# Selective scan on one Trainium2 core: two of eight time blocks formed by matmuls with a diagonal of B, one product in 32 on VectorE

## The chip, the cores and the metric

The kernel runs on one core of a Trainium2 chip. The metric is the device time of one execution in microseconds (us). Times per stage and per instruction come from one profiled execution.

The engines are TensorE (PE, with PEld for its weight loads), VectorE (DVE), ScalarE (ACT), GpSimd (POOL) and SyncE (SP), which here only issues DMAs.

## The reference, cut to what matters

The program is a decoder block: a Mamba mixer, a cross attention and a mixture of experts. The change touches the mixer alone. There, with 512 channels d, 64 states n, 1024 time steps and 2 batches:

```python
x_dbl = u @ W_xproj
Bm = x_dbl[..., DT_RANK:DT_RANK + D_STATE]
Cm = x_dbl[..., DT_RANK + D_STATE:]
delta = jax.nn.softplus(dt_r @ W_dt + b_dt)
A = -jnp.exp(A_log)

def step(h, inputs):
    d_t, B_t, C_t, u_t = inputs
    dA = jnp.exp(d_t[:, :, None] * A)
    h = h * dA + (d_t * u_t)[:, :, None] * B_t[:, None, :]
    y_t = jnp.einsum('bdn,bn->bd', h, C_t)
    return (h, y_t)
```

## The kernel before, in words

`stage_mixer_in` makes all that the scan reads: `u`, `delta`, `duT` (delta times u, transposed: time on the partitions, in eight blocks of 128), the columns `B` (time on the partitions) and the rows `C_dram` (in DRAM). Its work is a chain over TensorE, ScalarE, VectorE and GpSimd: projections, the convolution `u` on VectorE (lines 509 to 515), a softplus made of several passes (lines 456 to 472 and 541 to 548). On SP's queue stand the stores of the gates `sz` (line 337) and of `C` (line 341). `take_C(1)` on VectorE (line 527) waits until the first store of `C` has landed, because both use one buffer.

`stage_scan` runs 256 steps: 4 quarters (2 batches times 2 halves of the channels) of 64 states. A quarter is 4 turns of 16 steps. A step is one state n and has two tiles of 128 channels by 1024 time steps. Each tile i goes through five engines' work:

- ScalarE forms `inT` (line 680): `duT` times a column of `B`, 7 of the 8 time blocks of a step, 128x256 each. VectorE forms the eighth (line 791). ScalarE also makes the two `decay` tiles of a step, exp(delta times A) (line 686).
- TensorE transposes the 8 blocks of a tile into `inp` in PSUM (line 703), three tiles ahead of the sum below.
- VectorE runs the scan over time of `decay` and `inp` (line 798) into `state`.
- GpSimd multiplies `state` by `C_all`, the row of C of that state on all partitions (line 883), into `prod`.
- TensorE adds `prod`, transposed, into `yT` (line 711).

There are 2 buffers of `inT`, 2 of `inp`, 4 each of `decay`, `state`, `prod` and `C_all`. Every engine takes its work in the order of the code, and semaphores carry the order between them. SP loads one row of C, broadcast to 128 partitions, per step, when GpSimd is done with the buffer (lines 651 to 653). Every eight steps VectorE copies the next eight columns of `B` and of the rates into `B_now` and `rates_now` (`columns`, lines 781 and 782). Between quarters VectorE also takes `yT` (line 805), adds the skip term (line 814) and multiplies by the gates (line 822).

## Time and profile before

| | us |
|---|---|
| median of 3 runs | 1877.05 (1873.87 to 1883.76) |
| the profiled execution | 1875.16 |
| its span, first instruction to last | 1873.3 |
| the mixer's first stage, until the first scan | 179.7 |
| the scan, first to last | 1276.2 |
| what follows (output projection, attention, experts) | 417.4 |

The profiled execution lies within the runs. Its span is all of it but 1.9 us.

How to read the profile: it gives for each engine the time in which it was busy; instructions of one engine can overlap by some tenths of a us, so a mean duration is longer than the distance from one start to the next. Where the text needs what an instruction takes of its engine, it uses the distance between starts.

### The profile page before, as it was taken

Reading aid. Unit: us, or ns where it says so; the run is one execution under the profiler, and the core shown is the slowest. Engines: PE = TensorE matmul, PEld = TensorE weight load, DVE = VectorE, ACT = ScalarE, POOL = GpSimd, SP = SyncE. Lnnn points to the kernel's source line nnn. Section 1 sums busy time; section 2 is a strip of 40 time slices with the busy share of each in tenths; the row PEclk is TensorE's granted clock in tenths of the full one; section 3 lists DMA queues with packets and bytes.
Section 4 is the critical chain, followed back from the end, with each engine's and each line's share of the span. In section 5 each row is a group of like instructions: output and inputs, shape, how many; then the busy total and the mean of one; then the engine's idle time right before and its main releaser. Section 6 shows DMA issues by size and latency. Waiting matters only on the chain. (4 is left out here: it accounts for less than half of the span.)

```text
span 1873.3 us, 31368 instructions
## 1 busy us (share of the span) xinstructions
PE 1517.1 (81%) x10436; PEld 1256.8 (67%) x10436; DVE 1582.7 (84%) x1540; ACT 1453.7 (78%) x2638; POOL 1357.8 (72%) x617
## 2 busy tenths in 40 slices
PE   7977777777778888777888877788887869998897
PEld 3434777777677777766777777777777756777584
DVE  6676999999999999989999999999999535554357
ACT  3656999999989999989999999999999023232242
POOL 0144999999889999978999998999999102220633
PEclk9977999999999999989999999999999889997999
DMA  3002333323322333332233332233333346000464
GB/s 120 10 6 105 113 111 104 112 103 112 121 94 104 111 112 111 106 120 89 105 113 112 107 125 95 102 113 106 108 112 113 135 123 202 0 1 1 155 192 138
DMA packets 84001, 192.87 MB, mean 103 GB/s; under 512 B 9043, under 2 KB 46127, under 8 KB 83647
## 3 DMA queue, kind: packets, MB, share of 16 engines
q1 hardware_dynamic: 80831, 183.13, 28.4%
q0 software_dynamic: 3072, 8.39, 1.5%
q8 instruction: 66, 1.08, 0.2%
q14 instruction: 32, 0.26, 0.0%
HBM read 165.90 MB, written 25.59 MB: 102 GB/s over the span
## 5 line engine op out<-in xcount | busy, mean ns | idle before, releaser
L883 POOL TENSOR_TENSOR prod<-x,C_all 128x1024 f32<-128x1024 f32 x512 | 1218.3, 2395 | 72.8 <-DVE x L798 50.0
L798 DVE TENSOR_TENSOR_SCAN x<-decay,inp 128x1024 f32<-128x1024 f32 x512 | 1149.5, 2270 | 15.1 <-ACT decay L686 5.3
L703 PE MATMUL inp<-ident,inT 128*128 128x128 f32 x4096 | 558.6, 280 | 260.1 <-DVE x L798 129.5
L680 ACT ACTIVATE inT<-duT,B_now 128x256 f32<-128x256 f32 x1792 | 740.4, 495 | 16.5 <-PE inp L703 16.5
L703 PEld LDWEIGHTS inp<-ident,inT 128*128 128x128 f32 x4096 | 450.9, 143 | 353.8 <-ACT inT L680 160.5
L686 ACT ACTIVATE decay<-delta,rates_now 128x1024 f32<-128x1024 f32 x512 | 557.8, 1137 | 10.9 <-DVE x L798 10.9
L711 PE MATMUL yT<-ident,prod 128*128 128x128 f32 x4096 | 538.4, 275 | 2.5 <-POOL prod L883 2.5
L711 PEld LDWEIGHTS yT<-ident,prod 128*128 128x128 f32 x4096 | 469.9, 143 | 5.6 <-POOL prod L883 3.4
L1055 POOL TENSOR_TENSOR p<-p,den 128x1232 f32<-128x1232 f32 x16 | 36.0, 2249 | 119.4 <-DVE den L1019 119.4
L791 DVE TENSOR_SCALAR inT<-duT,B_now 128x256 f32<-128x256 f32 x256 | 116.4, 455 | 0.2 <-PE inp L703 0.2
L479 POOL TENSOR_TENSOR delta<-pos,delta 128x1024 f32<-128x1024 f32 x8 | 18.8, 2353 | 126.0 <-DVE delta L547 126.0
L1071 PE MATMUL s_ps<-G,xT 128*128 128x385 f32 (+1 forms) x192 | 72.2, 527 | 0.9 <-ACT xT L956 0.9
L1093 PE MATMUL o_ps<-vo_in,pT 128*128 128x256 f32 (+1 forms) x320 | 71.8, 379 | 0.0
L1236 POOL DMA_INDIRECT delta<-eo_dram,slot x32 | 31.0, 969 | 55.7 <-DMA eo_dram<-eo 46.6
L969 ACT ACTIVATE pT<-pT_ps 128x512 f32<-128x512 f32 (+1 forms) x48 | 21.9, 489 | 60.3 <-PE pT_ps L1083 59.6
L1093 PEld LDWEIGHTS o_ps<-vo_in,pT 128*128 128x128 f32 (+1 forms) x320 | 59.6, 190 | 7.4
L380 PE MATMUL mm<-xnT,w_in 128*128 128x512 f32 x128 | 60.3, 631 | 1.7 <-ACT xnT L417 1.7
L1229 POOL DMA_INDIRECT xs_dram<-x,slot x32 | 31.2, 976 | 37.7 <-DVE slot L1347 28.3
L1051 POOL MEMSET zero<- 128x256 f32 x1 | 0.3, 311 | 79.6 <-POOLq L62 79.6
L1071 PEld LDWEIGHTS s_ps<-G,xT 128*128 128x128 f32 x192 | 36.5, 197 | 29.0 <-issue 14.6
L1013 DVE SCALAR_TENSOR_TENSOR p<-s_ps,upper 128x385 f32<-128x385 f32 (+1 forms) x48 | 27.8, 584 | 30.0 <-PE s_ps L1071 29.9
L956 ACT ACTIVATE xT<-xT_ps 128x256 f32<-128x256 f32 x16 | 6.2, 386 | 58.5 <-PE xT_ps L1062 58.5
(181 smaller groups left out, 1180.5 us busy)
## 6 DMA issues: line engine op xcount, KB each, us to landing
C_all<-C_dram SPq DMA_DIRECT2D x256, 512.0 KB, 3.6
xs_dram<-zero SPq DMA_DIRECT2D x2, 2944.0 KB, 17.0
eo_dram<-eo SPq DMA_DIRECT2D x46, 128.0 KB, 2.0
xs<-xs_dram SPq DMA_DIRECT2D x22, 256.0 KB, 3.1
sz_dram<-sz SPq DMA_DIRECT2D x8, 512.0 KB, 2.6
sz_q<-sz_dram SPq DMA_DIRECT2D x4, 1024.0 KB, 6.6
vo_dram<-vo SPq DMA_DIRECT2D x2, 1232.0 KB
vo_in<-vo_dram SPq DMA_DIRECT2D x2, 1152.0 KB
```

What stands on the lines that cost most here:

```text
L380: last = nc.tensor.matmul(o[:, cols], w_in[:, k, j * P:(j + 1) * P], xnT[:, k, cols], start=(k == 0), stop=(k == KD - 1))
L680: last = nc.scalar.activation(inT[n % N_T][:, c, :], chunks(quarter)[:, c, :], ACT.Identity, scale=B_now[s][:, c, col:col + 1])
L686: nc.scalar.activation(decay[i % N_DECAY][:], mem["delta"][:, at.b, at.half * QM + k, :], ACT.Exp, scale=rates_now[s][:, k, col:col + 1]). ...
L703: last = nc.tensor.transpose(inp[i % N_IN][:, c * P:(c + 1) * P], inT[n % N_T][:, c, k * P:(k + 1) * P], mem["ident"][:])
L711: last = nc.tensor.matmul(yT[:, c, k * P:(k + 1) * P], prod[i % N_PROD][:, c * P:(c + 1) * P], mem["ident"][:], start=False, stop=False, i ...
L791: last = nc.vector.tensor_scalar(inT[n % N_T][:, c, :], chunks(quarter)[:, c, :], B_now[s % 2][:, c, col:col + 1], None, ALU.mult)
L798: nc.vector.tensor_tensor_scan(state[i % N_STATE][:], decay[i % N_DECAY][:], inp[i % N_IN][:], 0.0, ALU.mult, ALU.add).then_inc(scan_done, 1)
L883: nc.gpsimd.tensor_tensor(prod[i % N_PROD][:], state[i % N_STATE][:], C_all[n % N_C][:], ALU.mult).then_inc(prod_done, 1)
L1055: nc.gpsimd.tensor_tensor(p[s][:], p[s][:], den[s][:].unsqueeze(2).broadcast_to([P, H, S2]), ALU.mult).then_inc(p_done, 1)
L1071: last = nc.tensor.matmul(s_ps[g][:, 0:(h1 - h0) * S2], xT[s % 2][:, k, :], mem["G"][:, batch(s), k, h0 * S2:h1 * S2], start=(k == 0), sto ...
L1093: last = nc.tensor.matmul(o_ps[s % 2][:], pT[0:w, c, :], vo[0:w, batch(s), c, :], start=(c == 0), stop=(c == HJ_CHUNKS - 1))
L1229: nc.gpsimd.indirect_dma_start(mem[f"xs_dram{b}"], bass.IndirectOffsetOnAxis(ap=slot[b][:, k, i:i + 1], axis=0), x[:, b * BB + i, :], None ...
```

## The change

- **Diagonals of B.** For the last two of the eight time blocks nothing is formed on ScalarE or VectorE any more. TensorE multiplies the block of `duT` itself (as weights) by a 128x128 matrix that has the column of B on its diagonal (`B_diag`), which gives the transposed product in one matmul. ScalarE forms 6 blocks a step, and VectorE none.
- **Where the diagonals come from.** A DRAM tensor `diag_dram` per batch holds for each of 64 states 128 rows of 256 numbers. It is first filled with zeros, 8 MB per batch, by two DMAs that ScalarE issues. Then the values of B are written on the diagonals by DMAs of single 4-byte elements on SP's queue: for batch 0 by 32 DMAs of 512 elements in the mixer's first stage, for batch 1 by one DMA of 256 elements per step in the first quarter of the scan. SP loads one `B_diag` of 128 KB per step.
- **Columns.** `B_now` and `rates_now` are loaded by two DMAs every eight steps instead of VectorE's copies (except the first eight).
- **One product in 32.** Tile 17 of each turn's 32 is multiplied by C on VectorE, after the scan of tile 18; GpSimd skips it.
- **Late loads.** `skip`, `cx`, `mask` and `w_out` are loaded after the first quarter instead of ahead of the scan.

The core of the diff:

```diff
+def diagonal(states):
+    at = states.rearrange("n (p x) -> p n x", x=DIAG * P + 1)[:, :, 0:DIAG * P]
+    return at.rearrange("p n (c t) -> p c n t", t=P)[:, :, :, 0]
@@ stage_mixer_in, SP, between the stores of sz and of C
                 if b == 0:
+                    emptied(sp, ("B", 0, 0))
+                    sp.wait_ge(mem["diag_cleared"], 16 * NB)
+                    for n in range(0, NS, DIAG_STATES[0]):
+                        states = slice(n, n + DIAG_STATES[0])
+                        for c in range(DIAG):
+                            sp.dma_start(diagonal(mem["diag_dram"][0][states, :])[:, c, :], mem["B"][:, BB - DIAG + c, states],
+                                         allow_slow_non_contiguous=True).then_inc(mem["diag_out"], 16)
                     for c in range(NB):
@@ stage_mixer_in, ScalarE
+            def clear(b):
+                rows = mem["diag_dram"][b][:, 0:P * DIAG * P].rearrange("n (p x) -> p n x", p=P)
+                nc.scalar.dma_start(rows, zeros.unsqueeze(1).broadcast_to([P, NS, DIAG * P])).then_inc(mem["diag_cleared"], 16)
@@ stage_scan
-    ACT_CH = BB - 1
+    ACT_CH = BB - DIAG
+    DVE_PRODS = (17,)
@@ SP, one step
+                    sp.dma_start(B_diag[n % N_C][:], block_rows).then_inc(row_in[n % N_C], 16)
+                    if quarter == 0:
+                        sp.dma_start(diagonal(mem["diag_dram"][1][state_n, :]), mem["B"][:, BB - DIAG:BB, bass.ds(QD * NS + turn * BODY + n, 1)],
+                                     allow_slow_non_contiguous=True).then_inc(mem["diag_out"], 16)
...
+                    sp.dma_start(C_all[n % N_C][:], row.broadcast_to([P, L])).then_inc(row_in[n % N_C], 16)
@@ TensorE, one tile
-                for c in range(BB):
-                    last = nc.tensor.transpose(inp[i % N_IN][:, c * P:(c + 1) * P], inT[n % N_T][:, c, k * P:(k + 1) * P], mem["ident"][:])
+                for c in range(ACT_CH):
+                    nc.tensor.transpose(inp[i % N_IN][:, c * P:(c + 1) * P], inT[n % N_T][:, c, k * P:(k + 1) * P], mem["ident"][:])
+                if k == 0:
+                    pe.wait_ge(row_in[n % N_C], at.row_loads + (n // N_C + 1) * ROW_LOADS)
+                for c in range(ACT_CH, BB):
+                    last = nc.tensor.matmul(inp[i % N_IN][:, c * P:(c + 1) * P], chunks(quarter)[:, c, k * P:(k + 1) * P], B_diag[n % N_C][:, c - ACT_CH, :],
+                                            start=True, stop=True)
@@ VectorE
                     scan(at, i)
-                    if k == 0 and (not end or n + STEP_AHEAD < BODY):
-                        dve.wait_ge(in_full, at.tiles + QM * n + QM + IN_FREE)
-                        form(at, n + STEP_AHEAD)
+                    if i - 1 in DVE_PRODS:
+                        multiply(at, i - 1)
```

On ScalarE, in the mixer's first stage, between the normalized input's copies (`xnT`) and the copies of the projections (`xi`), the order before was:

```order
6 L441 ACTIVATE sd<-mv,eps 128x8 [waits mean_done]
7 L424 ACTIVATE xi<-mm 128x1024 [waits mm_full,zeroed]
...
13 L417 ACTIVATE xnT<-tp,vectors 128x512 [waits xnT_full] x4
14 L435 ACTIVATE u<-u 128x1024 [waits conv_step] x4
15 L424 ACTIVATE xi<-mm 128x1024 [waits conv_step,mm_full] x4
```

On the same engine and place it now is (`diag_dram<-duT` is a clear; its zeros lie in a corner of `duT`):

```order
6 L464 ACTIVATE sd<-mv,eps 128x8 [waits mean_done]
7 L447 DMA diag_dram<-duT 128x64x256
8 L442 ACTIVATE xi<-mm 128x1024 [waits mm_full,zeroed]
...
14 L435 ACTIVATE xnT<-tp,vectors 128x512 [waits xnT_full] x4
15 L447 DMA diag_dram<-duT 128x64x256
16 L458 ACTIVATE u<-u 128x1024 [waits conv_step] x4
17 L442 ACTIVATE xi<-mm 128x1024 [waits conv_step,mm_full] x4
```

Two DMA issues of 128x64x256 elements stand now in front of work that TensorE and VectorE wait for.

On VectorE, in the first turn of the scan, the order before was (`x` is the buffer in which `state` lies; SCALAR_TENSOR_TENSOR at line 798 is the scan):

```order
78 L791 TENSOR_SCALAR inT<-duT,B_now 128x256 [waits in_full]
79 L798 SCALAR_TENSOR_TENSOR x<-decay,inp 128x1024 [waits prod_done,decay_done,in_full] x2
80 L791 TENSOR_SCALAR inT<-duT,B_now 128x256 [waits in_full]
81 L798 SCALAR_TENSOR_TENSOR x<-decay,inp 128x1024 [waits prod_done,decay_done,in_full] x2
82 L791 TENSOR_SCALAR inT<-duT,B_now 128x256 [waits in_full]
83 L798 SCALAR_TENSOR_TENSOR x<-decay,inp 128x1024 [waits prod_done,decay_done,in_full]
84 L781 TENSOR_SCALAR B_now<-B 128x64
85 L782 TENSOR_SCALAR rates_now<-rates 128x16
```

There it now is:

```order
75 L849 SCALAR_TENSOR_TENSOR x<-decay,inp 128x1024 [waits prod_done,decay_done,in_full] x19
76 L857 TENSOR_TENSOR prod<-x,C_all 128x1024 [waits summed,row_in0,scan_done]
77 L849 SCALAR_TENSOR_TENSOR x<-decay,inp 128x1024 [waits prod_done,decay_done,in_full] x2
78 L849 SCALAR_TENSOR_TENSOR x<-decay,inp 128x1024 [waits prod_dve,decay_done,in_full]
```

VectorE's 16 small formings and 4 column copies of a turn are gone, and one product of 128x1024 stands behind the 19th scan.

On SP, between two steps of the scan's first quarter, one DMA stood before:

```order
20 L653 ISA [waits prod_done]
21 L653 DMA C_all<-C_dram 128x1024
22 L651 REGISTER_ALU
```

Now there are three, and every eighth step two more:

```order
56 L696 ISA [waits in_full]
57 L696 DMA B_diag0<-diag_dram0 128x256
58 L698 ISA
59 L698 DMA diag_dram1<-B 128x2x1
60 L674 ISA
61 L702 ISA [waits prod_done]
62 L702 DMA C_all0<-C_dram 128x1024
63 L705 ISA
64 L705 DMA B_now1<-B 128x6x8
65 L706 REGISTER_ALU
66 L706 DMA rates_now1<-rates 128x2x8
```

The load of the diagonal and the scattered elements stand ahead of the row of C in the queue.

## Rows read from the trace of the kernel before

**Rows 1.** Stretches of the scan: start:end, length, busy (x count) per engine, PEclk, DMA

```profile
179.70:490.80 311.10, 238.61 (x2030) 221.82 (x2029) 304.53 (x208) 311.10 (x576) 301.95 (x128) 0.99 0.33 116
490.80:580.40 89.60, 70.48 (x544) 62.38 (x542) 85.63 (x58) 81.91 (x152) 76.71 (x32) 0.94 0.26 94
...
811.20:904.10 92.90, 71.78 (x544) 62.96 (x542) 87.82 (x59) 82.25 (x152) 76.74 (x33) 0.93 0.26 91
904.10:1134.90 230.80, 186.47 (x1533) 165.75 (x1534) 230.80 (x158) 230.80 (x426) 227.93 (x97) 1.00 0.33 115
...
sum 1276.20, PE 1008.64 PEld 907.74 DVE 1255.53 ACT 1245.26 POOL 1215.79; mean PE 144.09 PEld 129.68 DVE 179.36 ACT 177.89 POOL 173.68
```

**Rows 2.** Groups of instructions, 904.1 to 1134.9 us: count | busy, mean ns | idle

```profile
L883 POOL TENSOR_TENSOR prod<-x,C_all 128x1024 f32<-128x1024 f32 x97 | 230.3, 2395 | 2.9
L798 DVE TENSOR_TENSOR_SCAN x<-decay,inp 128x1024 f32<-128x1024 f32 x98 | 218.7, 2265 | 0.0
...
L791 DVE TENSOR_SCALAR inT<-duT,B_now 128x256 f32<-128x256 f32 x48 | 23.5, 489 | 0.0
```

**Rows 3.** Timeline of ACT, one step: start, length in us, engine, line, count

```profile
660.81 2.89 ACT L680 ACTIVATE inT<-duT,B_now 128x256 f32<-128x256 f32 x7
663.61 2.17 ACT L686 ACTIVATE decay<-delta,rates_now 128x1024 f32<-128x1024 f32 x2
665.69 2.89 ACT L680 ACTIVATE inT<-duT,B_now 128x256 f32<-128x256 f32 x7
```

**Rows 4.** Timeline of DVE, one step

```profile
1299.91 4.45 DVE L798 TENSOR_TENSOR_SCAN x<-decay,inp 128x1024 f32<-128x1024 f32 x2
1304.29 0.50 DVE L791 TENSOR_SCALAR inT<-duT,B_now 128x256 f32<-128x256 f32 x1
1304.71 4.45 DVE L798 TENSOR_TENSOR_SCAN x<-decay,inp 128x1024 f32<-128x1024 f32 x2
```

**Rows 5.** Durations of single lines: count: ns min/median/max, first and last start

```profile
L883 POOL TENSOR_TENSOR prod<-x,C_all x512: 2343/2381/3257, 182.1 to 1456.1; 128x1024 f32<-128x1024 f32 x171
...
L822 DVE TENSOR_TENSOR u<-u,sz_q x8: 1198/1220/3393, 523.4 to 1470.7; 128x1024 f32<-128x1024 f32 x8
...
L483 POOL TENSOR_TENSOR xn<-delta,u x8: 2342/2364/3212, 89.3 to 164.9; 128x1024 f32<-128x1024 f32 x8
```

**Rows 6.** Timeline of PE: 64 passes of 64 columns; a tile of `inp`, of `yT`

```profile
69.04 7.36 PE L373 MATMUL mm<-w_x,u 128*128 128x64 f32 x64
...
1060.39 1.08 PE L703 MATMUL inp<-ident,inT 128*128 128x128 f32 x8 [0.30 <-ACT inT L680]
1061.30 1.04 PE L711 MATMUL yT<-ident,prod 128*128 128x128 f32 x8
```

**Rows 7.** Timeline of ACT and DVE in the mixer's first stage

```profile
15.90 0.30 ACT L441 ACTIVATE sd<-mv,eps 128x8 f32<-128x8 f32 x1 [1.39 <-DVE mv L498]
...
45.06 3.03 ACT L417 ACTIVATE xnT<-tp,vectors 128x512 f32<-128x512 f32 x4
...
52.94 0.81 DVE L511 TENSOR_SCALAR u<-xi,vectors 128x1024 f32<-128x1024 f32 x1 [12.81 <-ACT xi L424]
...
76.44 1.29 DVE L521 COPY B<-mm 128x512 f32<-128x512 f32 x2 [4.66 <-PE mm L373]
...
132.53 1.22 DVE L528 COPY C_sb<-mm 64x1024 f32<-64x1024 f32 x1 [4.21 <-PE mm L386]
```

**Rows 8.** Issues of two DMAs of zeros (1 KB rows) in the experts' stage

```profile
L949 SPq DMA_DIRECT2D xs_dram<-zero x2: 470/3998/7527, 1551.2 to 1551.7; - x2
```

**Rows 9.** Windows over the same DMAs; the last number is GB/s

```profile
1559.00:1561.00 2.00, 2.00 (x10) 1.25 (x9) 0.86 (x2) 0.08 (x1) 0.00 (x0) 1.00 1.09 388
...
1571.00:1573.00 2.00, 2.00 (x11) 1.77 (x10) 0.70 (x2) 1.29 (x2) 0.00 (x0) 1.00 0.46 159
```

**Rows 10.** The load of a row of C: issue in ns, and landing in us

```profile
L653 SPq DMA_DIRECT2D C_all<-C_dram x256: 332/333/434, 175.3 to 1439.5; - x128
...
DMA to landing us min/median/max: 3.3/3.6/8.4
```

More of the change, by code:

```diff
@@ L448, in _ @@
             copy_x(1)
+            clear(1)
             convolved(0)
@@ L625, in __init__ @@
                 self.b, self.half = divmod(quarter, QD)
+                self.turns = quarter * TURNS + turn
                 self.ends = isinstance(turn, int) and turn == TURNS - 1
@@ L629, in __init__, with product @@
                 self.subs = quarter * (NS // SUB) + turn * (BODY // SUB)
-                self.C_loads = quarter * (NS // N_C * 16) + turn * (BODY // N_C * 16)
+                self.row_loads = quarter * (NS // N_C * ROW_LOADS) + turn * (BODY // N_C * ROW_LOADS)
+        def product(eng, at, i):
+            back, j = divmod(i, TILES)
+            pool_before = sum(1 for t in range(j + 1) if t not in DVE_PRODS)
+            dve_before = j + 1 - pool_before
+            if j in DVE_PRODS:
+                eng.wait_ge(prod_dve, (at.turns + back) * DVE_TURN + dve_before + DVE_PROD_FREE)
+            else:
+                eng.wait_ge(prod_done, (at.turns + back) * POOL_TURN + pool_before + PROD_FREE)
         def chunks(quarter):
@@ L645, in _ @@
             for quarter in range(QUARTERS):
                 b, half = divmod(quarter, QD)
-                with nc.sync.Fori(0, TURNS) as turn:
-                    at = Turn(quarter, turn)
-                    for n in range(BODY):
-                        sp.wait_ge(prod_done, at.tiles + QM * (n - N_C) + QM + PROD_FREE)
-                        row = mem["C_dram"][b, bass.ds(turn * BODY + n, 1), :]
-                        sp.dma_start(C_all[n % N_C][:], row.broadcast_to([P, L])).then_inc(C_in[n % N_C], 16)
+                if half == 0:
+                    sp.wait_ge(mem["diag_out"], 16 * sum(DIAG_DMAS[:b + 1]))
@@ L771, in _ @@
             dve.sem_inc(scan_done, SCAN_FREE)
+            dve.sem_inc(prod_dve, DVE_PROD_FREE)
             nc.vector.memset(zeros[:], 0.0).then_inc(zeros_set, 1)
[L774 to L792 removed]
             def scan(at, i):
@@ L824, in steps @@
             def steps(at, first=False, last=False):
-                end = last and at.quarter == QUARTERS - 1
                 for i in range(TILES):
-                    n, k = divmod(i, QM)
-                    if k == 0 and n % SUB == SUB // 2 and not (end and n > SUB):
-                        columns(at, n // SUB + 1)
                     if first and at.quarter and i == BACK:
```

107 lines of the change are left out of this document (67 added, 40 removed).

## Prediction, made before the changed kernel ran

> **What bounds the kernel now.** I first cut the span into stages, then looked in the longest one for engines with no idle time. The scan takes 1276.2 of 1873.3 us [rows 1], so a tenth of a us per step (256 steps) is worth 26 us. A turn of 16 steps takes 311.1 / 4 = 77.8 us in the first quarter and 230.8 / 3 = 76.9 us in the steady turns of a later one: 4.86 and 4.81 us a step. A turn that follows the end of a quarter takes 89.6 or 92.9 us [rows 1]. In the steady turns three engines are full: in 230.8 us ScalarE and VectorE are busy 230.8 us and GpSimd 227.9 [rows 1]. The reader should see that no single engine is "the" bound:
>
> - ScalarE: 7 formings start 2.80 us before the decays (0.40 each), the two decays 2.08 us before the next forming: 4.88 us a step [rows 3].
> - VectorE: two scans 4.38 us from start to start (2.19 each), then a forming 0.42: 4.80, with the column copies 4.81 [rows 4]. It has no idle time in front of its scans [rows 2].
> - GpSimd: 230.3 us for 97 products, 2.37 each, 4.75 a step [rows 2], with 2.9 us of idle time. Its shortest product takes 2.34 [rows 5].
>
> ScalarE's 4.88 is hidden in later quarters by the lead that it wins at each quarter's end; in the first, which has no such lead, the step is 4.86. TensorE is the one engine with room: 32 passes a step, eight in 0.91 us (0.114 each) [rows 6], are 3.6 us.
>
> So taking work from one engine alone gains next to nothing, and one must ask what each of the three has left.
>
> **The change, part by part, in a steady turn of 16 steps.**
>
> ScalarE loses one forming a step: 6 x 0.40 + 2.08 = 4.48, **71.7 us a turn**.
>
> VectorE loses 16 formings and 4 column copies and gains one product: 32 x 2.19 = 70.1 plus the product. Its nearest row is the gating by `sz`, also 128x1024 with both inputs in SBUF: 1.20 us alone, 3.39 at worst, when it waits behind a product of GpSimd [rows 5]. I take 2.0, since here GpSimd is always in a product and half of one is left on average: **72.1 us** (71.3 to 73.5).
>
> GpSimd does 31 products. Without VectorE's formings nothing short interrupts it any more, so I take the shortest, 2.34: 72.5 us. VectorE's one product blocks it: line 483 took 3.21 instead of 2.36 when it met such an instruction [rows 5], so 0.85 more. Then a cost that no row shows: while VectorE is at its product, the next scan is late. GpSimd can lag behind the scan by less than three products, because a tile's `inp` is made on TensorE only after the sum of the product four tiles back. At the skip GpSimd uses up that lag: it wins 2.3 us by not doing tile 17, VectorE loses 2.0 us, and the two meet with about 0.8 us of waiting for the scan of tile 19. Bounds: 0, if the lag is full, and 2.0. Sum **74.2 us a turn** (73.4 to 75.4), 4.64 a step.
>
> GpSimd is the last of the three, and the turn goes from 76.9 to about 74.2, not to VectorE's 72.1.
>
> The Trainium skill ("SBUF — State Buffer", section "Who interferes with whom") says that a DVE instruction with two SBUF inputs contends with a GpSimd instruction that reads SBUF, that `tensor_scalar` can do so in its two-port mode, and that the loser blocks fully. The trace agrees: the gating took 1.20 or 3.39, and line 483 2.36 or 3.21 [rows 5]. By that rule the removed formings also give GpSimd back its time, which is why 2.34 and not 2.37 stands above; with 2.37 the turn would be 75.1.
>
> TensorE: 4 of the 32 passes a step become matmuls of full f32. Line 373, 32 matmuls with 64 columns each, shows 64 passes in 7.36 us, two passes of 0.115 each [rows 6]. So a diagonal matmul costs at least 0.23 instead of 0.114; 28 x 0.114 + 4 x 0.23 = 4.1 us a step, hidden under 4.64. That cover is 0.5 us a step. Were it gone, by twice the price of a diagonal matmul, TensorE would set the step at 5.0.
>
> The new wait of TensorE for `row_in` ties `inp` to the row of C, and everything behind it on TensorE, the sums too, would wait. The row is issued when the product seven tiles back is done, and TensorE asks for it after the sum four tiles back: three products, 7.0 us. The row lands 3.6 us after issue [rows 10]. With an issue of 0.33 us for each of up to four other DMAs ahead of it, it takes 5 us: hidden. Transfer time is no bound: 128 KB more a step is 0.34 us at the 388 GB/s of [rows 9]. I put this at nothing.
>
> The turns after a quarter's end: 12.7 and 16.0 us above a steady turn, mean 14.4, which is VectorE's taking, skipping and gating and waits around them. None of it is touched: 72.1 + 14.4 = 86.5 us.
>
> Scan: 13 turns x 74.2 = 964.6, three x 86.5 = 259.5, together 1224 us, against 1276: **52 us less**.
>
> **The mixer's first stage.** The two clears are issued by ScalarE and hold it. The row for this: two DMAs of 3.0 MB of zeros in 1 KB rows; the first issue took 0.47 us, the second 7.53 [rows 8]. When it was through, at 1559.2, some 12.7 us of transfer at 388 GB/s were still to come (in the window from 1571 it falls to 159 GB/s, so it ends near 1571.9) [rows 9], 4.9 MB. So the queue takes about 4.9 MB of such rows at once and then holds the issuer. A clear is 8.4 MB: 3.5 MB must leave first, **9 us of hold** each, and 22 us of transfer.
>
> The first clear is issued at 16.2 us [rows 7] and holds ScalarE to about 26. The convolution on VectorE that follows shifts by some 6 us, but had 12.8 us of idle time behind it [rows 7], so I count 0.5 us, for TensorE's slots. The second is issued at 48.1, when the copies of `xnT` end, and VectorE's second convolution, which starts at 52.9, comes 9 us later. It also ends 9 us later; but VectorE then waited 4.7 us for TensorE anyway, before the copy of B at 76.4 [rows 7]. So about **5.5 us** are left on the path (0 if the hold is short, 25 if each clear holds for its whole 22 us).
>
> The scattered elements: 16384 for batch 0, on SP's queue ahead of the first store of `C`. They start when B is there, 76.4 + 1.3 + 5.5 = 83 us [rows 7]; the clears are through by 48.1 + 22 and some start-up, 72. `take_C(1)`, at 132.5 + 5.5 = 138 us [rows 7], waits for that store: 55 us less 3 of landing are free, 3.2 ns an element over all 16 engines. No row shows a 4-byte element written. From below: 32 issues of 0.33 us [rows 10], 11 us. From above, if an element cost a 1 KB row: 1 KB at 388 GB/s is 2.6 ns [rows 9], 43 us, done at 126. Both are hidden, so I count nothing, with little room on the upper side.
>
> The Trainium skill ("DMA: Bandwidth & Descriptors", sections "Specifications" and "Rules for kernel authors") says that transfers under 512 B are done as read-modify-write and that a non-contiguous last dimension becomes one descriptor per element. No run here shows the price of either. It speaks against this part of the change and is the second rival.
>
> The late loads take four issues off SP before the first row of C; now a diagonal comes first, and the first `inp` needs both. I count nothing, 1 us at most either way. Later work (417 us) is untouched.
>
> **Sum.** 1875.2 (the profiled execution) - 52 + 6 = 1829; the median is 1.9 us above that execution, so I say **1830 us**.
>
> **Rivals.**
>
> 1. VectorE or GpSimd run freer: the lag is full at the skip, no product is blocked, the clears hold briefly. 13 x 72.5 + 3 x 84 = 1194, 82 us less, and 2 in the mixer: 1797. For: [rows 5] has 2.34. Against: the two products must meet in SBUF. Chance 0.10.
> 2. The scattered elements are slow: above 3.2 ns each `take_C(1)` waits, and the mixer with it. It is the one mechanism that could end above the time before: the gain of 47 us is used up at 3.2 + 47 / 16.4 = 6.1 ns an element, and with the 0.5% at 6.6 ns, 2.5 times a 1 KB row. Then 1887 or more. Chance that it costs 10 to 40 us (1840 to 1867): 0.10; that it ends slower than before: 0.07.
> 3. A wait takes the place of the gain: rows late at TensorE, or TensorE too slow with full f32 passes between scan and scan, and the step stays at 4.75. 256 x 4.75 + 3 x 14.4 = 1259, 17 us less: 1866 with the mixer. For: [rows 1] has the clock at 0.93 after a quarter. Against: 0.5 us of room a step. Chance 0.13, half of it within 0.5% of before.
> 4. The change doesn't do what it says: if the diagonal matmuls cost far more than 0.23, so that TensorE sets the step at 5.0, the scan takes 256 x 5.0 + 43 = 1323 and the kernel 1930. Chance 0.02.
>
> The forecast has 0.58. The range reaches over rival 3 and most of rival 2 above, and about half of rival 1 below: 1804 to 1868. A measurement of this kernel tells 0.5%, 9 us, from no change. Faster by more than that: 0.58 + 0.10 + 0.10 + 0.06 = 0.84; same 0.07; slower 0.09.
>
> **What would show it.** In the changed profile: steady turns of about 74 us with GpSimd busy above 98% and VectorE idle by 2 to 3 us a turn on the wait for products; ScalarE's step 4.48; eight passes of `inp` with two diagonal blocks in about 1.15 us; ScalarE idle for 9 us after each clear; the copy of C at about 138 us with no wait on a DMA. I am wrong if the steady turn is above 75.5 or below 73, if the first scan starts later than 187 us or before 181, or if TensorE waits for `row_in`.

## The result, and the profile after

| | before | after |
|---|---|---|
| median (us) | 1875.46 (1873.07 to 1883.76) | 1805.43 (1801.06 to 1808.6) |
| profiled execution | 1875.16 | 1808.56 |
| its span | 1873.3 | 1806.8 |
| until the first scan | 179.7 | 185.8 |
| the scan | 1276.2 | 1202.3 |
| what follows | 417.4 | 418.7 |

The ratio is 0.961, with an interval of 0.9573 to 0.9647. The medians of this table are those of the runs in which both kernels stood side by side. The prediction, 1830 us, had the sign and the place of the gain right, but not its size: on the 1877.05 us of the runs of before shown ahead of it, 0.961 is 1803.8 us, just below the range's low end of 1804 (the median of 1805.43 lies just above it). The scan gave 73.9 us, not 52; the mixer cost the 6 us predicted, but, as the runs below show, for another reason.

The stretches of the scan in the changed kernel, which answer to [rows 1]: the first turn, then steady turns by three with a turn after a quarter's end between them (start:end, length, busy time and count of PE, PEld, DVE, ACT and POOL, PEclk, DMA share, GB/s).

```profile
185.80:257.30 71.50, 68.18 (x558) 62.01 (x557) 71.25 (x34) 71.50 (x129) 69.00 (x30) 0.98 0.52 153
257.30:477.60 220.30, 210.04 (x1730) 191.24 (x1730) 218.08 (x100) 218.39 (x388) 220.04 (x94) 1.00 0.51 153
477.60:560.30 82.70, 73.89 (x602) 66.94 (x601) 78.58 (x41) 72.69 (x129) 75.39 (x32) 0.98 0.41 129
560.30:780.60 220.30, 209.91 (x1730) 191.21 (x1729) 218.04 (x101) 217.95 (x385) 220.06 (x94) 1.00 0.47 149
780.60:863.40 82.80, 74.24 (x602) 66.84 (x600) 78.23 (x40) 72.57 (x129) 75.29 (x32) 0.98 0.41 129
863.40:1083.80 220.40, 210.03 (x1730) 191.32 (x1730) 217.80 (x101) 218.02 (x385) 220.15 (x94) 1.00 0.46 149
1083.80:1167.70 83.90, 75.38 (x602) 67.90 (x601) 78.42 (x40) 72.54 (x129) 75.31 (x32) 0.96 0.39 127
1167.70:1388.10 220.40, 209.04 (x1721) 190.26 (x1721) 217.99 (x100) 211.36 (x371) 220.14 (x94) 1.00 0.44 143
```

Twelve steady turns take 881.4 us, 73.4 each. GpSimd is busy for 220.1 of 220.4 us, ScalarE for 218.0 and VectorE for 217.8, so GpSimd alone is full. The others have more room than these numbers say, since a record is longer than what the instruction takes of its engine: by the distance between starts VectorE's work is 32 x 2.18 + 1.2 = 71.0 us a turn, 2.4 below the turn. The first turn takes 71.5, and there VectorE is the full one (71.25) and GpSimd is not: it has not fallen behind the scan yet. The three turns after a quarter take 82.7, 82.8 and 83.9.

The groups of the steady turns from 863.4 to 1083.8 us, which answer to [rows 2] (count, busy us, mean ns, idle before):

```profile
L937 POOL TENSOR_TENSOR prod<-x,C_all 128x1024 f32<-128x1024 f32 x94 | 222.5, 2422 | 0.2
L849 DVE TENSOR_TENSOR_SCAN x<-decay,inp 128x1024 f32<-128x1024 f32 x98 | 219.0, 2273 | 2.6 <-issue 0.6
```

GpSimd's products (L937) have 0.2 us of idle time in three turns. The idle time is now VectorE's, 2.6 us in front of scans.

How long single lines take over the whole kernel, which answers to [rows 5] (count: ns min/median/max, first and last start):

```profile
L937 POOL TENSOR_TENSOR prod<-x,C_all x496: 2351/2388/3359, 188.3 to 1389.9; 128x1024 f32<-128x1024 f32 x166
...
L857 DVE TENSOR_TENSOR prod<-x,C_all x16: 1193/1199/1268, 227.8 to 1358.5; 128x1024 f32<-128x1024 f32 x16
...
L882 DVE TENSOR_TENSOR u<-u,sz_q x8: 1191/1218/1448, 508.7 to 1404.7; 128x1024 f32<-128x1024 f32 x8
```

VectorE's product takes 1.20 us every time, never near 3.4. The reader should look at the skip itself. VectorE's timeline around it, in a steady turn:

```profile
902.88 4.63 DVE L849 TENSOR_TENSOR_SCAN x<-decay,inp 128x1024 f32<-128x1024 f32 x2
907.43 1.20 DVE L857 TENSOR_TENSOR prod<-x,C_all 128x1024 f32<-128x1024 f32 x1
908.55 4.46 DVE L849 TENSOR_TENSOR_SCAN x<-decay,inp 128x1024 f32<-128x1024 f32 x2
```

And GpSimd's:

```profile
907.59 3.28 POOL L937 TENSOR_TENSOR prod<-x,C_all 128x1024 f32<-128x1024 f32 x1
```

GpSimd has skipped tile 17 and its next product reads the state of scan 18, on which VectorE's product follows at once. VectorE starts 0.16 us earlier (907.43 and 907.59) and runs at its full speed; GpSimd, second, takes 3.28 instead of the 2.33 from start to start of its other products. GpSimd starts 0.15 or 0.16 us behind VectorE at all 16 such places. So the pair costs GpSimd 0.95 us, costs VectorE nothing, and in a steady turn there is next to no wait (0.09 us at most in front of that product): a GpSimd turn is 30 x 2.333 + 3.3 = 73.3 us. The Trainium skill ("SBUF — State Buffer", section "Who interferes with whom") has the sentence "Issue order, not op shape, decides who blocks." The trace agrees, with 1.20 against 3.28 here.

One step on ScalarE, which answers to [rows 3], and TensorE's turn for a tile, which answers to [rows 6]:

```profile
902.80 2.51 ACT L745 ACTIVATE inT<-duT,B_now 128x256 f32<-128x256 f32 x6
905.21 2.17 ACT L751 ACTIVATE decay<-delta,rates_now 128x1024 f32<-128x1024 f32 x2
907.47 2.51 ACT L745 ACTIVATE inT<-duT,B_now 128x256 f32<-128x256 f32 x6
```

```profile
907.57 1.09 PE L781 MATMUL yT<-ident,prod 128*128 128x128 f32 x8
908.50 0.82 PE L767 MATMUL inp<-ident,inT 128*128 128x128 f32 x6
909.16 0.61 PE L772 MATMUL inp<-B_diag,duT 128*128 128x128 f32 x4
909.60 1.04 PE L781 MATMUL yT<-ident,prod 128*128 128x128 f32 x8
```

Six formings take 2.41 us of ScalarE to the start of the decays. Two decays take 2.07, if their 2.17 overlap with what follows by 0.1 as the formings do; together 4.48 (it starts the next step after 4.67, having waited). The two diagonal blocks are four passes. At this place TensorE waits for nothing: the sum takes it 0.93 us (907.57 to 908.50) and a tile of `inp` 1.10 (908.50 to 909.60), 2.03 of the 2.33 that a tile has.

### The profile page after: what moved, and what is told of

It reads as the page before. It is cut to its first block and busy times, and to the rows that moved or that the text cites. A ratio compares the mean times of both kernels' runs of the same rounds, so it can differ in the third digit from the quotient of the medians.

```text
span 1806.8 us, 34129 instructions
## 1 busy us (share of the span) xinstructions
PE 1649.4 (91%) x11460; PEld 1379.4 (76%) x11460; DVE 1503.5 (83%) x1239; ACT 1364.0 (75%) x2382; POOL 1319.2 (73%) x601
## 5 line engine op out<-in xcount | busy, mean ns | idle before, releaser
L937 POOL TENSOR_TENSOR prod<-x,C_all 128x1024 f32<-128x1024 f32 x496 | 1179.6, 2433 | 41.8 <-DVE x L849 40.1
L745 ACT ACTIVATE inT<-duT,B_now 128x256 f32<-128x256 f32 x1536 | 640.0, 496 | 30.2 <-PE inp L772 22.9
L781 PE MATMUL yT<-ident,prod 128*128 128x128 f32 x4096 | 552.9, 278 | 43.8 <-POOL prod L937 6.0
L781 PEld LDWEIGHTS yT<-ident,prod 128*128 128x128 f32 x4096 | 451.1, 142 | 105.9 <-POOL prod L937 102.8
L767 PE MATMUL inp<-ident,inT 128*128 128x128 f32 x3072 | 430.9, 277 | 24.9 <-DVE x L849 15.1
L767 PEld LDWEIGHTS inp<-ident,inT 128*128 128x128 f32 x3072 | 344.1, 142 | 62.8 <-DVE x L849 32.6
L772 PE MATMUL inp<-B_diag,duT 128*128 128x128 f32 x2048 | 314.5, 276 | 0.5 <-DMA C_all<-C_dram 0.5
L772 PEld LDWEIGHTS inp<-B_diag,duT 128*128 128x128 f32 x2048 | 270.7, 193 | 0.9 <-DMA C_all<-C_dram 0.9
L1023 ACT ACTIVATE pT<-pT_ps 128x512 f32<-128x512 f32 (+1 forms) x48 | 21.8, 489 | 60.4 <-PE pT_ps L1137 59.5
L398 PEld LDWEIGHTS mm<-xnT,w_in 128*128 128x128 f32 x128 | 26.4, 210 | 36.3 <-issue 33.9
```

Source lines behind the costliest of these rows:

```text
L398: last = nc.tensor.matmul(o[:, cols], w_in[:, k, j * P:(j + 1) * P], xnT[:, k, cols], start=(k == 0), stop=(k == KD - 1))
L745: last = nc.scalar.activation(inT[n % N_T][:, c, :], chunks(quarter)[:, c, :], ACT.Identity, scale=B_now[s][:, c, col:col + 1])
L767: nc.tensor.transpose(inp[i % N_IN][:, c * P:(c + 1) * P], inT[n % N_T][:, c, k * P:(k + 1) * P], mem["ident"][:])
L772: last = nc.tensor.matmul(inp[i % N_IN][:, c * P:(c + 1) * P], chunks(quarter)[:, c, k * P:(k + 1) * P], B_diag[n % N_C][:, c - ACT_CH, :] ...
L781: last = nc.tensor.matmul(yT[:, c, k * P:(k + 1) * P], prod[i % N_PROD][:, c * P:(c + 1) * P], mem["ident"][:], start=False, stop=False, i ...
L937: nc.gpsimd.tensor_tensor(prod[i % N_PROD][:], state[i % N_STATE][:], C_all[n % N_C][:], ALU.mult).then_inc(prod_done, 1)
```

## Experiments

All edits are to the changed kernel. For each, the one row that carries the verdict is the window over its three steady turns before the last quarter's end (columns as above). Ratios are to the kernel before.

### No product on VectorE

```diff
-    DVE_PRODS = (17,)
+    DVE_PRODS = ()
```

> The changed kernel without VectorE's product: GpSimd does all 32 products of a turn. Theory (GpSimd's products set the turn, 2.33 us from start to start in the changed kernel's steady turns): a steady turn goes from 73.4 to 32 x 2.33 = 74.7 us, the turns that VectorE sets (the first, and those after a quarter's end) get about 1.2 us shorter, together some 10 us more than the changed kernel's 1805. Rival (ScalarE or TensorE sets the turn): the steady turn stays at 73.4, and the time is the same or lower.

Measured: 1824.49 us, ratio 0.9722 (0.9696 to 0.9748). A steady turn took 223.9 / 3 = 74.6 us:

```profile
868.30:1092.20 223.90, 210.50 (x1728) 192.28 (x1728) 219.36 (x96) 219.98 (x384) 223.90 (x97) 1.00 0.47 147
```

GpSimd is busy for all of it, with 32 products of 2.333. So the rest of the change (the diagonals, the DMA columns and the late loads) gives 52 us, and the one product another 19, of which 16.2 lie in the scan (1218.5 and 1202.3). With it, GpSimd saves one product of 2.33 and loses 0.95 by the block; 1.4 of that would be left, and 74.6 - 73.4 = 1.2 were found. The steady turn is the 74.7 of the expectation, the total isn't its 1815: the first turn didn't get 1.2 us shorter but longer (72.8 and 71.5), and the turns after a quarter stayed (83.1, 83.1, 84.1, against 82.7, 82.8, 83.9). So VectorE's product costs nothing in those.

### The product one scan earlier

VectorE multiplies tile 17 right after scan 17 instead of after scan 18.

```diff
-                    if i - 1 in DVE_PRODS:
-                        multiply(at, i - 1)
+                    if i in DVE_PRODS:
+                        multiply(at, i)
```

> VectorE multiplies tile 17 right after its own scan instead of after the scan of tile 18. Theory (the product is cheap, 1.19 us, only because it starts when GpSimd has just run dry): now GpSimd has started product 16 some 0.1 us earlier, VectorE waits for it and its product lasts about 3.5 us; scan 18 is 3.4 us late, and GpSimd waits for it: steady turn about 75.7, 1830 in all. Rival (the place does not matter): the product lasts 1.2 us, turn 73.4, 1805.

Measured: 1841.71 us, ratio 0.9819 (0.98 to 0.9838).

```profile
885.10:1112.40 227.30, 211.04 (x1727) 192.49 (x1726) 223.85 (x101) 218.37 (x387) 216.81 (x94) 0.99 0.47 145
```

```profile
L857 DVE TENSOR_TENSOR prod<-x,C_all x16: 2109/3224/3492, 226.1 to 1389.9; 128x1024 f32<-128x1024 f32 x16
```

A turn takes 75.8 us, as expected, and 1.2 more than with no product on VectorE at all. The total is 12 us above the expected 1830. Of the 36.2 us that the scan is longer than the changed kernel's, 29 are in the steady turns, 3 in the first and 4 in those after a quarter. VectorE's product now finds GpSimd in a product, so VectorE is the one that waits: 3.22 us at the median instead of 1.20. The scan of tile 18 is late by that, and GpSimd, which skipped tile 17, waits for it. In the first quarter's last turn:

```profile
451.77 4.75 POOL L937 TENSOR_TENSOR prod<-x,C_all 128x1024 f32<-128x1024 f32 x2
459.87 2.37 POOL L937 TENSOR_TENSOR prod<-x,C_all 128x1024 f32<-128x1024 f32 x1 [3.36 <-DVE x L849]
```

GpSimd is idle for 3.36 us. This is the kind of wait that the prediction put at 0.8 us for the changed kernel. It exists, but in the order with the product one scan earlier. The same product, one scan later, is worth 36 us of the whole.

### Two products a turn

```diff
-    DVE_PRODS = (17,)
+    DVE_PRODS = (9, 25)
```

> VectorE takes two products of 32 (tiles 9 and 25) instead of one (tile 17). Theory: GpSimd needs 30 x 2.33 + 2 x 0.93 = 71.8 us a turn, VectorE 32 x 2.18 + 2 x 1.19 = 72.1 to 72.6, so VectorE becomes the bound by a hair: steady turn 72.6, 12 x 0.8 us less, some 4 us back in the four other turns, 1800. Rival (VectorE's product was hidden by luck of its place, and a second one meets GpSimd badly): the product lasts 2 to 3.4 us and the turn 74 or more, 1812 or more.

```diff
-    DVE_PRODS = (17,)
+    DVE_PRODS = (17, 29)
```

> Two products on VectorE as in the run before, but tiles 17 and 29 instead of 9 and 25. In the earlier run the turn after a quarter's end took 86 to 87 us against 83 with tile 17 alone, though the steady turn fell to 72.2. Theory (there the product of tile 9 stands among VectorE's skip and gating work, all of it in GpSimd's way): with 17 and 29 the steady turn stays at 72.2, and the turn after a quarter's end goes back to about 83.5: 10 us less than with 9 and 25, 1790. Rival (any second product costs VectorE more in that turn): 1799 again. If 12 tiles between the products are too few for GpSimd, the steady turn is above 72.5.

The first gave 1799.49 us, ratio 0.9593 (0.9577 to 0.9609), the second 1794.17, 0.9549 (0.9518 to 0.958). Three steady turns, and a turn after a quarter, of the first:

```profile
859.90:1076.50 216.60, 209.28 (x1731) 190.05 (x1728) 216.53 (x104) 215.81 (x385) 216.10 (x91) 1.00 0.48 152
```

```profile
772.80:859.90 87.10, 76.26 (x603) 69.62 (x601) 82.00 (x41) 72.36 (x129) 72.15 (x31) 0.94 0.38 122
```

And of the second:

```profile
861.90:1080.10 218.20, 209.23 (x1728) 190.07 (x1728) 217.55 (x104) 216.50 (x385) 216.11 (x91) 1.00 0.47 151
```

```profile
779.10:861.90 82.80, 73.64 (x600) 66.80 (x600) 79.64 (x42) 72.78 (x129) 74.03 (x31) 0.98 0.41 128
```

With 9 and 25 VectorE is full (216.53 of 216.6): 72.2 us a turn, 32 x 2.18 + 2 x 1.20, and all 32 products take 1.19 to 1.26 us, which answers the rival. But in a turn after a quarter the product of tile 9 stands among the first ten tiles, where VectorE also takes `yT`, adds the skip and gates: 85.8 and twice 87.1 us. So the 1799.49 met the expected 1800 by two misses that cancel: the steady turns gave 15 us and not 9.6, and the four others cost 11.5, not 4. With 17 and 29 that turn is 82.8, as with one product, but the steady turn is 72.7: between 29 and the next 17 lie 20 tiles, in which GpSimd (2.333 a product) loses 20 x 0.15 = 3 us on the scan (2.18), more than its lag holds. The scans of tiles 14 to 18 then start 2.33 apart instead of 2.18. The expectation had seen the danger in the 12 tiles between the two, not in these 20; its 72.2 and 1790 were missed by 0.5 and 4.

The two runs name the version that has both:

```diff
-    DVE_PRODS = (17,)
+    DVE_PRODS = (13, 29)
```

> Two products of a turn on VectorE, tiles 13 and 29: 16 tiles apart, as 9 and 25 are, but behind the disturbed first ten tiles of a turn that follows a quarter's end. Steady turns: as with tiles 9 and 25, 72.2 us (VectorE full: 32 x 2.18 + 2 x 1.2), against 72.7 us for tiles 17 and 29, whose unequal distances use up GpSimd's lag. Turns after a quarter's end: 82.8 us as with 17 and 29, against 85.8 to 87.1 with 9 and 25. Scan 13 x 72.2 + 3 x 82.9 = 1187 us against 1194.7 and 1198.8: about 1788 to 1791 in all. Rival: the position does not matter and the turns are those of 17 and 29: 1794.

Measured: **1792.27 us** (1789.98 to 1792.97), ratio 0.9531 (0.9507 to 0.9554), the lowest here.

```profile
855.30:1071.90 216.60, 209.26 (x1728) 190.08 (x1728) 216.50 (x103) 215.60 (x385) 216.08 (x91) 1.00 0.48 151
```

```profile
771.60:855.30 83.70, 75.19 (x600) 68.63 (x600) 79.78 (x42) 72.77 (x129) 74.12 (x31) 0.96 0.39 128
```

The steady turn is 72.2, as expected; the turns after a quarter are 83.6 to 83.8, 0.8 above what was expected, and the scan takes 1190.4 us, 3 more than the expected 1187, so that the median lies 1 us above the expected range. The medians of this kernel and of 17 and 29 are 2 us apart, with intervals that overlap, so the total alone doesn't tell them apart; the turns do.

### One diagonal block, and VectorE forms again

First with one of the eight blocks by a diagonal, so that ScalarE keeps its 7 formings and VectorE has none:

```diff
-DIAG = 2
+DIAG = 1
```

> One diagonal block; ScalarE forms 7 blocks as before the change, VectorE none; all else as in the changed kernel. Theory (ScalarE was one of three bounds): ScalarE has 7 x 0.40 + 2.08 = 4.88 us a step, the steady turn is 78.1 us and the scan about 1265, the time 1868. Rival (VectorE's relief alone made the gain): steady turn 73.4, time 1805.

Measured: 1862.37 us, ratio 0.9914 (0.9882 to 0.9945).

```profile
892.40:1126.30 233.90, 190.10 (x1633) 177.74 (x1632) 217.02 (x99) 233.90 (x433) 222.92 (x95) 1.00 0.40 129
```

ScalarE is busy for all 233.9 us, 4.87 a step, 78.0 a turn. That is worse than the 76.9 of a steady turn before [rows 1], where the lead won at a quarter's end had covered it (the other two engines being nearly as slow). Freeing VectorE and part of GpSimd is worth 15 us in all as long as ScalarE keeps its work. In the scan it is 13 us, and all of it comes from the three turns after a quarter, which give 22 us, while the steady turns of the later quarters cost 9. The second of the three, which took 92.9 us before:

```profile
809.30:892.40 83.10, 72.00 (x571) 63.22 (x570) 78.37 (x40) 78.52 (x145) 73.21 (x31) 0.98 0.35 110
```

The three take 83.7, 83.1 and 83.8 us, nearly as in the changed kernel, against 89.6, 92.9 and 90.3 before. They don't need ScalarE's relief.

Then the 6 formings of ScalarE and one diagonal block, but the eighth block on VectorE:

```diff
-DIAG = 2
+DIAG = 1
-    ACT_CH = BB - DIAG
+    ACT_CH = BB - 2
...
+            def form(at, n):
...
+                nc.vector.tensor_scalar(inT[n % N_T][:, ACT_CH, :], chunks(quarter)[:, ACT_CH, :], B_now[s % 2][:, ACT_CH, col:col + 1], None, ALU.mult).then_inc(inT_dve, 1)
...
                     scan(at, i)
+                    n, k = divmod(i, QM)
+                    if k == 0 and (not (last and at.quarter == QUARTERS - 1) or n + 2 < BODY):
+                        dve.wait_ge(in_full, at.tiles + QM * n + QM + IN_FREE)
+                        form(at, n + 2)
                     if i - 1 in DVE_PRODS:
```

A forming now stands between scan 18 and VectorE's product of tile 17.

> One diagonal block instead of two; VectorE forms the other block (as it did before the change), ScalarE still 6; column copies stay DMAs, the one product stays on VectorE. Theory (VectorE's forming was one of three bounds): VectorE has 32 x 2.18 + 16 x 0.42 + 1.2 = 77.7 us a turn, so the steady turn is 77 to 78 and the time about 1860. Rival (ScalarE was the bound before, and its relief alone made the gain): steady turn stays at 73.4 to 74.

Measured: 1925.61 us, ratio 1.0261 (1.0241 to 1.0281): slower than before. A steady turn took 240.5 / 3 = 80.2 us against the 77 to 78 expected:

```profile
930.20:1170.70 240.50, 202.88 (x1632) 181.42 (x1632) 240.30 (x149) 223.53 (x385) 221.29 (x94) 0.98 0.39 123
```

```profile
L866 DVE TENSOR_TENSOR prod<-x,C_all x16: 3372/3378/3383, 229.0 to 1471.3; 128x1024 f32<-128x1024 f32 x16
```

VectorE is the bound, and here its product takes 3.38 us at every one of its 16 times. 32 x 2.18 + 16 x 0.42 + 3.38 = 79.9. The rival, with ScalarE as the only bound, is out. The time is 65 us above the expected 1860: against the changed kernel the steady turns cost 82 us, the first 12 and those after a quarter 29. VectorE and GpSimd at one of the 16 places:

```profile
723.51 0.32 DVE L858 TENSOR_SCALAR inT<-duT,B_now 128x256 f32<-128x256 f32 x1
723.75 3.38 DVE L866 TENSOR_TENSOR prod<-x,C_all 128x1024 f32<-128x1024 f32 x1
```

```profile
723.66 2.38 POOL L953 TENSOR_TENSOR prod<-x,C_all 128x1024 f32<-128x1024 f32 x1 [2.21 <-DVE x L851]
```

GpSimd has waited 2.21 us for scan 18 and starts as it ends; VectorE has the forming to do first, comes second and pays. It would be wrong to read from this that the late engine pays. In the kernel with one diagonal block GpSimd waits for scan 18 in the same way (2.3 to 2.5 us in the steady turns), but no forming stands there, and VectorE's product takes 1.20 us:

```profile
699.66 3.28 POOL L937 TENSOR_TENSOR prod<-x,C_all 128x1024 f32<-128x1024 f32 x1 [2.52 <-DVE x L849]
```

With 9 and 25 VectorE is the full engine, and its product costs 1.20 too. So what decides is whether VectorE's product follows directly on the scan that GpSimd's next product reads: 1.20 us where it does, 3.38 where a forming of 0.42 us stands between them.

### Three diagonal blocks

```diff
-DIAG = 2
+DIAG = 3
```

> Three diagonal blocks; ScalarE forms 5 blocks, TensorE makes 6 full f32 matmuls a step instead of 4; the clears are 12 MB each and the scattered elements half as many again. Theory (GpSimd sets the turn, ScalarE no longer): steady turn unchanged, 73.3 to 73.6. TensorE's tile gets 0.12 us longer, so the scan comes 0.12 us later after each sum: 0 to 3 us in all, 1805 to 1810. Rival (ScalarE still sets part of it): less than 1800. Second rival (TensorE's room is used up): steady turn above 74.5.

Measured: 1806.19 us, ratio 0.9622 (0.9588 to 0.9656), no different from two.

```profile
862.00:1082.20 220.20, 218.15 (x1826) 202.06 (x1825) 217.81 (x101) 201.79 (x337) 219.55 (x94) 1.00 0.51 164
```

ScalarE's busy time falls from 218.0 to 201.8 us and the turn stays at 73.4: ScalarE has no part in the bound. TensorE has 38 passes a step instead of 36 and still hides. Where it waits for nothing, a tile of `inp` takes it 1.22 us now and the sum 0.93, 2.15 of the 2.29 that a tile has on average. A fourth block would add 0.12 once more (an estimate from the step from two to three), which leaves next to nothing.

### The four loads back ahead of the scan

```diff
+            sp.dma_start(skip[:], io["skip"]).then_inc(ld_late, 16)
+            sp.dma_start(mem["cx"][:], io["ctx_1024"].rearrange("b j d -> j b d")).then_inc(ld_late, 16)
+            sp.dma_start(mem["mask"][:], io["mask_BxS2_bk1"].rearrange("b j -> (b j)").unsqueeze(0).broadcast_to([P, NB * S2])).then_inc(ld_late, 16)
+            sp.dma_start(w_out[:], io["L0_attn_W_out"].rearrange("(m p) n -> p m n", p=P)).then_inc(ld_w, 16)
             for quarter in range(QUARTERS):
...
-                if quarter == 0:
...
```

> skip, cx, mask and w_out are loaded ahead of the scan again, before the first diagonal, as in the kernel before. Theory (these loads are worth one start-up, as TensorE's first tile waits for the first row): from SP's first issue of the stage to the first scan it takes 1.5 to 4 us longer than the 6.9 us of the changed kernel, the rest is the same: 1807 to 1809. Rival: hidden behind ScalarE's first formings and decays, no difference.

Measured: 1807.4 us, ratio 0.9626 (0.9596 to 0.9656): the total can't tell it from the changed kernel. The start of the scan can. VectorE in the changed kernel, and then in this one:

```profile
185.80 2.29 DVE L849 TENSOR_TENSOR_SCAN x<-decay,inp 128x1024 f32<-128x1024 f32 x1 [6.71 <-PE inp L772]
```

```profile
183.44 2.29 DVE L848 TENSOR_TENSOR_SCAN x<-decay,inp 128x1024 f32<-128x1024 f32 x1 [8.94 <-PE inp L771]
```

From the start of the last `duT` copy (176.98 and 172.40 us) to the first scan 8.8 us pass in the changed kernel and 11.0 here; the first diagonal's load stands behind four issues, and TensorE waits for it 2.7 us instead of 0.5. From SP's first issue it is 6.9 and 9.5 us, 2.6 more, within the expected 1.5 to 4. So the late loads are worth 2.2 us at that place. Before, it was 8.0 us (171.66 to 179.66), with ScalarE's `decay` as the last wait: the first diagonal costs the changed kernel 0.8 us of its own there.

### The changed kernel once more

> The changed kernel itself, nothing edited, to see whether its mixer's first stage repeats. If the later first scan (185.8 us against 179.7 before) were the work of the change (the clears or the scattered elements), it must come at 185.8 again. If it is TensorE's granted clock, which was 0.71 from 80 to 90 us in that execution and 1.00 in kernels whose mixer code is the same and whose first scan came at 180.6 to 181.6 us, it may come at either, and the times fall into two groups some 5 us apart. The scan itself: 1202.3 us again, within 1 us.

The mixer did not repeat. In its profiled execution the first scan came at 182.8 us, not 185.8, and the scan took 1202.0. Its five times were 1803.03, 1809.55, 1802.82, 1809.51 and 1803.17 us, three with a mean granted clock of 0.966 or 0.967 and two with 0.961. Ratio 0.9607 (0.958 to 0.9635). The kernel before has two such groups as well: in the nine executions beside these, five at 1874.88 to 1879.31 us with 0.959 or 0.960, and four at 1881.31 to 1884.41 with 0.954 or 0.955. So they don't come with the change. The window from 80 to 90 us of the mixer, of the kernel before, of the changed one, and of the changed one once more:

```profile
80.00:90.00 10.00, 8.95 (x21) 2.91 (x19) 6.03 (x5) 7.45 (x8) 3.03 (x2) 1.00 0.09 20
```

```profile
80.00:90.00 10.00, 10.00 (x17) 2.77 (x16) 4.90 (x4) 6.40 (x6) 0.93 (x1) 0.71 0.77 4
```

```profile
80.00:90.00 10.00, 10.00 (x24) 3.33 (x23) 5.93 (x5) 6.97 (x7) 0.94 (x1) 1.00 0.66 3
```

The granted clock of TensorE (the number after POOL's) is 1.00 in the first and third, that is 2.4 GHz throughout, and 0.71 in the second, part of the time at 1.2 GHz, in a stretch in which VectorE and ScalarE wait for its projections (and in which TensorE itself was busy throughout). The kernel before, and all kernels with the changed kernel's mixer code (the last copy of `duT` ends the mixer):

| kernel | PEclk, 80 to 90 us | last `duT` copy (us) | first scan (us) |
|---|---|---|---|
| before | 1.00 | 171.7 | 179.7 |
| changed | 0.71 | 177.0 | 185.8 |
| product one scan earlier | 0.70 | 177.0 | 186.3 |
| products 17 and 29 | 0.70 | 177.4 | 186.0 |
| changed, once more | 1.00 | 174.2 | 182.8 |
| no product | 1.00 | 172.5 | 181.6 |
| products 9 and 25 | 1.00 | 172.7 | 181.4 |
| products 13 and 29 | 1.00 | 172.5 | 181.9 |
| four loads ahead of the scan | 1.00 | 172.4 | 183.4 |

What differs between the kernels with the change lies only in the scan, which comes later. So some 4 us of the 6.1 come and go with the clock, and 1.7 to 3.1 stay (the last row, with its loads, left out). The two groups of times of one and the same kernel agree with it; that the clock is their whole cause is not shown (of the 5.6 us between the spans of the two profiled executions 3.0 lie in the mixer, 0.3 in the scan and 2.4 behind it).

The kernels with one and three diagonal blocks scale the clears and the scattered elements by a half and by one and a half. Their clock is 1.00 from 80 to 90 us, too, and the last copy of `duT` comes at 172.4 us with one block (172.1 where VectorE forms the other) and at 173.3 with three: 0.5 to 1.6 us later than before. That is what clears and elements together are worth there by these kernels; which of the two it is stays open.

## Why the prediction was right or wrong

**What bounds the kernel.** Right. Three engines were full; with ScalarE left at its load the gain is small (one diagonal, 0.9914, and a steady turn of 78.0), with all three relieved it is large, and GpSimd is the last in the steady turns.

**GpSimd's 74.2 us a turn: the term that was mis-sized.** It had 31 x 2.34, 0.85 for the block and 0.8 for waiting. Measured: 73.4, as 30 x 2.333 + 3.3, with a block of 0.95 and no wait. The failed step is "At the skip GpSimd uses up that lag: ... the two meet with about 0.8 us of waiting". It rested on a delay of 2.0 us on VectorE, and the delay was 1.20. In the turn shown above scan 19 starts at 908.55 and takes 2.28, so it ends at 910.83; GpSimd's product of tile 18, 3.28 from 907.59, ends at 910.87. The state is there 0.04 us before GpSimd asks for it. With a delay of 2.0 it would have been 0.8 late, as the prediction had it. The bound of 0 for that wait was the right value. The turn as a whole, 74.2 against 73.4, is worth 9.0 us over twelve turns.

**VectorE's product, taken as 2.0, measured 1.20.** This is the step behind the one before: "since here GpSimd is always in a product and half of one is left on average" is the mistake. The two engines are not in random phase. VectorE's product follows the scan that GpSimd's next product reads, and VectorE, which ran it, is first by 0.16 us. Where it isn't (the product one scan earlier) the cost is 3.22, and the 75.8 us of that turn lie above the range that the prediction gave for this one.

**First turn, 74.2 predicted, 71.5 measured.** GpSimd begins without lag and may fall behind for a whole turn, so VectorE sets it. The prediction named the lag as a buffer but didn't let the first turn use it. 2.7 us.

**Turns after a quarter: the largest miss, 10.1 us.** Predicted 3 x 86.5, measured 82.7, 82.8 and 83.9, 249.4 in all. The step that failed is "None of it is touched". The prediction let the 14.4 us for the work between quarters, which it had from two of the three such turns, stand on VectorE's new 72.1. With the measured 71.3 (32 x 2.19 + 1.2) in its place, 11.4, 11.5 and 12.6 are left of the 14.4. But VectorE's product isn't what sets these turns, as with none at all they take 83.1, 83.1 and 84.1. What shortened them is that VectorE forms no more: with one diagonal block, where ScalarE still has its 7 formings, they take 83.7, 83.1 and 83.8, and where VectorE forms again 92.9, 91.9 and 93.7 (with the product at 3.38). The 16 formings are 6.7 us a turn by their 0.42, and these turns became 6.4 to 10.1 us shorter, although VectorE got a product of 1.2. The forecast of 86.5 gave them 4.4 us on average (from 90.9). A part of what goes beyond 6.7 is in the rows: the gating by `sz` (L882) took 1.22 us at the median and 1.45 at most, where it had taken up to 3.39 when it waited behind GpSimd [rows 5], and VectorE's idle time on `inp` early in these turns, 1.1 us in the turn from 811 to 904 before, was zero in the one from 780 to 863 after. The formings, too, had been slow in that turn before (573 ns on average, 489 in steady turns [rows 2]). How much each of these is worth was not taken apart.

**ScalarE 4.48 a step, TensorE hidden.** Right. The diagonal matmul costs two passes, as assumed: six transposes and four passes stand where eight transposes stood. A tile's `inp` takes 1.10 us where nothing is waited for, near the 1.15 named. With three blocks it still hides. Rival 4 is out.

**`row_in` hidden.** Right in the steady turns. TensorE waited for a DMA ahead of a diagonal twice in the whole scan, 1.4 us in all; 0.48 of it are at the scan's start.

**The mixer: +5.5 predicted, +6.1 found, and the reason was wrong.** The step was "the queue takes about 4.9 MB of such rows at once and then holds the issuer". Issue and landing of the two clears:

```profile
L447 ACTq DMA_DIRECT2D diag_dram<-duT x2: 379/410/442, 15.5 to 48.8; - x2
...
DMA to landing us min/median/max: 25.6/26.0/26.5
```

ScalarE issued 8.4 MB in 0.44 and 0.38 us and went on. Its timeline around the second:

```profile
46.57 2.36 ACT L435 ACTIVATE xnT<-tp,vectors 128x512 f32<-128x512 f32 x3
48.82 0.38 ACTq L447 DMA_DIRECT2D diag_dram<-duT  x1
48.83 0.77 ACT L435 ACTIVATE xnT<-tp,vectors 128x512 f32<-128x512 f32 x1
49.49 3.88 ACT L458 ACTIVATE u<-u 128x1024 f32<-128x1024 f32 x4
```

There is no gap of 9 us. So 4.9 MB under way is not what holds an issuer, at least not ScalarE; what held SyncE for 7.53 us in [rows 8] stays open. Where the 6.1 us lie is read off three rows of VectorE that answer to [rows 7]:

```profile
54.44 0.81 DVE L537 TENSOR_SCALAR u<-xi,vectors 128x1024 f32<-128x1024 f32 x1 [12.80 <-ACT xi L442]
...
77.94 1.29 DVE L547 COPY B<-mm 128x512 f32<-128x512 f32 x2 [4.67 <-PE mm L391]
...
135.83 1.22 DVE L554 COPY C_sb<-mm 64x1024 f32<-64x1024 f32 x1 [3.66 <-PE mm L404]
```

The second convolution and the copy of `B` are late by 1.5 us each, and `duT` at the end by 5.3 (176.98 against 171.66): 3.8 us come between 78 and 172 us, where the clock fell, and 0.8 at the first diagonal. Where the first 1.5 come from is not shown. In the kernel with no product, with the clock at 1.00, `duT` is late by 0.9 in all. That the sum of the forecast met the measured 6.1 was luck.

**The scattered elements, rival 2.** Hidden, as forecast. The copy of `C` at 135.83 waits for TensorE, not for a DMA. The 32 DMAs were issued from 79.3 to 100.7 us, and the last had landed at 108.0:

```profile
L355 SPq DMA_DIRECT2D diag_dram<-B x32: 402/508/1597, 79.3 to 100.7; - x32
```

**Rival 3, the step stays at 4.75.** Out: 4.59. Rival 1, "VectorE or GpSimd run freer", is what happened in the scan: it named the full lag, but also an unblocked product (there is one block of 0.95 a turn), and gave 1194 for the scan where 1202.3 was measured. Its chance of 0.10 was too low, since its argument against, "the two products must meet in SBUF", does not say which of them pays.

**The signs of being wrong.** None of them showed the miss: the steady turn (73.4) lies between 73 and 75.5, the first scan (185.8) between 181 and 187, and TensorE waited for `row_in` for 1.4 us in all. They were set too wide to catch a wait of 0.8 us a turn, and there was none for the turns after a quarter, where the largest miss was.

**The total.** 21.8 of the 24.6 us between forecast and median are the scan (2.7 + 9.0 + 10.1). The changed kernel's later stages took 1.3 us more, and its median lies 3.1 us below its profiled execution (one of the longer group of times), where that of before lay 1.9 above.

## What to carry to other kernels

When two engines contend for one resource, don't average over their phase: find what both wait for and who comes first after it. In this kernel the same VectorE product cost 1.20 us right behind the scan that GpSimd's next product read, and 3.38 with a forming of 0.42 between them; moving it by one scan was worth 36 us of 1805. And where turns of several kinds make up a stage, ask of each kind what it loses by the change: here the turns after a quarter became 6 to 10 us shorter with VectorE's formings gone, and didn't feel the product at all. Where a helper takes one item in many from a full engine, space the items evenly against the lag that the buffers allow, and keep them out of stretches where the helper has other work.
